# Carried sums inside the gather's block, dense groups beside level 2, dst rows and dst node data in other places

**Profiler page.** The page is one execution under the profiler, slowest core; times in us unless marked ns, Lnnn a source line. Parts: engine busy times, 40 slices in busy tenths (PEclk is TensorE's granted clock), DMA queues, the critical chain, the costliest instruction groups (busy, mean ns, idle before and its releaser), DMA issues. The chain is left out here.

```text
span 4375.8 us, 68892 instructions
## 1 busy us (share of the span) xinstructions
PE 3299.8 (75%) x24692; PEld 2919.9 (67%) x24692; DVE 2811.5 (64%) x3569; ACT 2416.0 (55%) x3788; POOL 2403.9 (55%) x2125
## 2 busy tenths in 40 slices
PE   6969858885888867787785867688778869688552
PEld 5967747774777757676685766676557758677452
DVE  6969848885688846686682229587228848587431
ACT  0048748885788847575572223576347734487210
POOL 5757768884566513774126740675027710577376
PEclk9979979997999979898897889899889979899775
DMA  2343339984454457553876859553765549654441
GB/s 72 94 130 91 86 100 305 301 294 171 129 147 147 128 159 216 181 193 116 241 220 197 252 176 324 178 193 133 225 206 189 176 133 322 201 194 160 148 147 60
DMA packets 676501, 780.42 MB, mean 178 GB/s; under 512 B 73823, under 2 KB 529201, under 8 KB 676280
## 3 DMA queue, kind: packets, MB, share of 16 engines
q1 hardware_dynamic: 597144, 668.03, 47.7%
q0 software_dynamic: 62720, 101.20, 9.2%
q10 hardware_dynamic: 16416, 8.26, 0.6%
HBM read 467.64 MB, written 312.10 MB: 178 GB/s over the span
## 5 line engine op out<-in xcount | busy, mean ns | idle before, releaser
L1247 POOL DMA_INDIRECT ring<-level,idx_lvl x784 | 874.0, 1115 | 870.0 <-POOLq L164 632.1
L264 PE MATMUL psum<-center,buf 128*128 128x128 f32 x5880 | 753.8, 285 | 134.0 <-DVE buf L392 74.1
L264 PEld LDWEIGHTS psum<-center,buf 128*128 128x128 f32 x5880 | 713.6, 198 | 208.3 <-DVE buf L392 101.3
L255 PE MATMUL psum<-ident,buf 128*128 128x128 f32 x4312 | 589.5, 286 | 339.4 <-DVE buf L392 142.2
L398 DVE TENSOR_REDUCE small<-buf 128x7 f32<-128x896 f32 x560 | 601.6, 1081 | 329.7 <-ACT buf L331 283.5
L255 PEld LDWEIGHTS psum<-ident,buf 128*128 128x128 f32 x4312 | 501.7, 147 | 397.2 <-DVE buf L392 145.5
L359 ACT ACTIVATE buf<-psum,cols 128x896 f32<-128x896 f32 x560 | 597.8, 1096 | 140.0 <-PE psum L255 139.9
L392 DVE TENSOR_TENSOR buf<-psum,small 128x896 f32<-128x896 f32 x448 | 479.1, 1084 | 82.3 <-ACT small L351 80.5
L331 ACT ACTIVATE buf<-psum 128x896 f32<-128x896 f32 x420 | 386.2, 920 | 244.7 <-PE psum L264 239.3
L419 DVE SCALAR_TENSOR_TENSOR buf<-buf 128x896 f32<-128x896 f32 x252 | 274.6, 1094 | 166.3 <-ACT buf L359 165.8
L1808 DVE TENSOR_TENSOR buf<-psum,extra 128x896 f32<-128x896 f32 x168 | 182.5, 1086 | 260.9 <-PE psum L1683 143.8
(11 more groups left out here) (198 smaller groups left out, 6405.6 us busy)
## 6 DMA issues: line engine op xcount, KB each, us to landing
level<-buf SPq DMA_DIRECT2D x280, 448.0 KB, 4.7
extra<-sums SPq DMA_DIRECT2D x168, 448.0 KB, 4.3
buf<-level SPq DMA_DIRECT2D x168, 448.0 KB
sums<-extra SPq DMA_DIRECT2D x140, 448.0 KB
buf<-in_x_dram SPq DMA_DIRECT2D x112, 448.0 KB, 4.0
out_dram<-buf SPq DMA_DIRECT2D x112, 448.0 KB, 2.5
extra<-match SPq DMA_DIRECT2D x101, 448.0 KB, 5.4
ring<-match SPq DMA_DIRECT2D x39, 448.0 KB, 5.1
```

What stands on the lines that cost most here:

```text
L255: mm = pe.transpose(ps(j)[:, t * P:(t + 1) * P], B(j, k)[:, t * P:(t + 1) * P], self.ident)
L264: mm = pe.matmul(ps(j)[:, at], B(j, k)[:, at], m, start=not bias, stop=not bias or last_of_bank(t))
L1247: pool.indirect_dma_start(out=rows[IN[j]][:, k * P:(k + 1) * P], out_offset=None, in_=table, in_offset=bass.IndirectOffsetOnAxis(ap=idx_lv ...
```

**Old kernel.**

| what | value |
|---|---|
| time, median of 3 | 4369.16 us (4368.28 to 4378.69) |
| profiled execution | 4377.65 us, its span 4375.8 us |
| granted clock, mean | 0.903 |
| TensorE busy | 3299.8 us, 75% of the span |
| VectorE busy | 2811.5 us, 64% |
| ScalarE busy | 2416.0 us, 55% |
| GpSimd busy | 2403.9 us, 55% |
| DMA moved | 780.42 MB, mean 178 GB/s |

**Computes.**

```python
x = _layernorm(x + L0(x))   # two layers: elu(layernorm(h + segment_sum(norm * h[src], dst)))
x = _layernorm(x + L1(x))   # relu(segment_sum(relu(obj[src] + rel(edge_attr) + obj[dst]), dst))
x = _layernorm(x + L2(x))   # two sage layers: h @ W_self.T + mean(h[src]) @ W_neigh.T + b, relu between
x = _layernorm(x + L3(x))   # segment_sum(x[src] / sqrt(deg[src] * deg[dst]), dst)
```

**Patch.**

- The first block keeps 12 of its 20 dense groups. Its GpSimd gathers the src rows (196 asks of 128 rows) and their node data (196); the dst rows (196) are no longer fetched there. A source group has six asks where it had eight, and 224 asks stand ahead of the first one where 364 did.
- The dst rows are gathered beside level 0, in the place of the dst node data, and stored two groups later.
- The dst node data is fetched by GpSimd in the update blocks of levels 2, 3 and 4, and light_weights, which needs it, runs after level 4.
- sum_relational becomes relational_beside_dense: 28 edge groups in two buffers, and eight dense groups in the other two, in four unrolled iterations.
- carry_sums, a block of its own, becomes the stages carry1 to carry5 in the gather's block. The last of its subtractions, whose result nothing read, is gone.
- The plans have new times; those of the blocks beside the other levels move by small amounts.

```diff
+RELATIONAL_DENSE = 8
+DST_INFO = {2: (0, 66), 3: (66, 130), 4: (130, 196)}
...
-        DENSE_IT = 5
+        DENSE_IT = 3
-        assert (DENSE_IT + sum(n for n, _ in BESIDE.values())) * US == DENSE
+        assert (DENSE_IT + sum(n for n, _ in BESIDE.values())) * US + RELATIONAL_DENSE == DENSE
...
-            EARLY = 18
+            EARLY = 20
...
-                    if it == 0:
-                        for p in range(RING):
-                            sp.wait_ge(rows_out[p], 16 * (NG // RING))
+                    sp.wait_ge(rows_out[j], 16 * (it + 1))
...
-                        for n in stores_after(US * it + j, US * it + j + 1):
-                            store_ring(sp, n)
...
-                ROWS_D, INFO = ET, 2 * ET
+                for g in range(NG):
+                    wait(pool, rows_out[g % RING], 16 * (g // RING))
+                    for k in range(G):
+                        t = g * G + k
+                        pool.indirect_dma_start(
+                            out=ring(g)[:, k * P:(k + 1) * P], out_offset=None, in_=x,
+                            in_offset=bass.IndirectOffsetOnAxis(ap=idx_src[:, t:t + 1], axis=0),
+                        ).then_inc(rows_in[g % RING], 16)
+                pool.wait_ge(node_out, 16)
 
                 def ask(lo, hi):
-                    for q in range(lo, min(hi, 3 * ET)):
-                        t = q % ET
-                        if ROWS_D <= q < INFO:
-                            if q == ROWS_D:
-                                pool.wait_ge(node_out, 16)
-                            pool.indirect_dma_start(
-                                out=info_flat[:, t, :], out_offset=None, in_=node_dram,
-                                in_offset=bass.IndirectOffsetOnAxis(ap=idx_node[:, t:t + 1], axis=0),
-                            ).then_inc(info_in, 16)
-                        else:
-                            n, ids = (t // G, idx_src) if q < ROWS_D else (NG + t // G, idx_dst)
-                            if t % G == 0:
-                                wait(pool, rows_out[n % RING], 16 * (n // RING))
-                            pool.indirect_dma_start(
-                                out=ring(n)[:, (t % G) * P:(t % G + 1) * P], out_offset=None, in_=x,
-                                in_offset=bass.IndirectOffsetOnAxis(ap=ids[:, t:t + 1], axis=0),
-                            ).then_inc(rows_in[n % RING], 16)
-
-                FIRST = 3 * ET - 8 * NG
+                    for t in range(lo, min(hi, ET)):
+                        pool.indirect_dma_start(
+                            out=info_flat[:, t, :], out_offset=None, in_=node_dram,
+                            in_offset=bass.IndirectOffsetOnAxis(ap=idx_node[:, t:t + 1], axis=0),
+                        ).then_inc(info_in, 16)
+
+                EACH = 6
+                FIRST = ET - EACH * NG
                 ask(0, FIRST)
 
                 def source(stage, it, j):
                     if stage[:-1] == "ask":
-                        k = FIRST + 8 * (US * it + j)
-                        ask(*((k, k + 3), (k + 3, k + 6), (k + 6, k + 8))[int(stage[-1])])
+                        k = FIRST + EACH * (US * it + j) + 2 * int(stage[-1])
+                        ask(k, k + 2)
...
-                sum_relational(nc, locals(), level, tables[level], dst_tables[level])
-            carry_sums(nc, locals(), level)
+                relational_beside_dense(nc, locals(), level, tables[level], dst_tables[level])
             update_rows(nc, locals(), level, dst_tables)
-            if level == 0:
+            if level == 4:
...
+        carry = Carry(nc, env, sem, ctx, level)
...
+            def keep(n):
+
+                sp.wait_ge(fetched[n % 3], 16 * G * (n // 3 + 1))
+                sp.dma_start(edge_rows(env["dst_x"], n), wide(ring[:, 5 + n % 3, :])).then_inc(fetched_out[n % 3], 16)
...
+                        if not (first(it) and j < 2):
+                            keep(n - 2)
...
+                elif stage == "carry5" and is_last(it, N_IT):
+                    carry.store(sp)
...
+                    wait(pool, fetched_out[n % 3], 16 * (n // 3))
                     for k in range(G):
-                        t = ET + n * G + k
+                        t = n * G + k
                         pool.indirect_dma_start(
-                            out=info_flat[:, t, :], out_offset=None, in_=env["node_dram"],
-                            in_offset=bass.IndirectOffsetOnAxis(ap=idx_node[:, t:t + 1], axis=0),
-                        ).then_inc(info_in, 16)
+                            out=ring[:, 5 + n % 3, k * P:(k + 1) * P], out_offset=None, in_=env["x"],
+                            in_offset=bass.IndirectOffsetOnAxis(ap=env["idx_dst"][:, t:t + 1], axis=0),
+                        ).then_inc(fetched[n % 3], 16)
...
+                elif stage == "carry1":
+                    if is_last(it, N_IT):
+                        carry.turn(pe, taken, NG)
+                elif stage == "carry3":
+                    if is_last(it, N_IT):
+                        carry.reached(pe)
...
+                elif stage == "carry2":
+                    if is_last(it, N_IT):
+                        carry.keep(dve)
+                elif stage == "carry4":
+                    if is_last(it, N_IT):
+                        carry.divide(dve)
...
+def relational_beside_dense(nc, env, level, table, dst_table):
...
+    N_IT, SLOTS, EDGES = 4, 2, 7
+    assert N_IT * EDGES == NG and N_IT * SLOTS == RELATIONAL_DENSE
+    edge_stages = dict.fromkeys(("eload", "egather", "ejoin", "eturn_z", "ecopy_z", "eturn_a", "ecopy_a", "emessage",
+                                 "erelu", "esum", "ecopy", "eends"), EDGES)
+    edge_stages.update(dict.fromkeys(("carry1", "carry2", "carry3", "carry4", "carry5"), 1))
+    PLAN = Plan(RELATIONAL_PLAN, slots=[0, 500], others=edge_stages)
+    base = (env["DENSE_IT"] + sum(n for l, (n, _) in BESIDE.items() if l < level)) * US
...
+                if stage == "eload":
+                    wait(sp, joined, n - 1)
+                    sp.dma_start(wide(B(b, 3)), edge_rows(dst_table, n)).then_inc(more_in[b], 16)
+                    wait(sp, a_turned, n - 1)
+                    sp.dma_start(wide(B(b, 4))[:, 0:G - 1, :],
+                                 edge_attr[bass.ds(n * GW, GW - P), :].rearrange("(k p) d -> p k d", p=P)
+                                 ).then_inc(more_in[b], 16)
...
+            for n in range(NG):
+                wait(pool, z_turned, n - 1)
                 for k in range(G):
-                    t = g * G + k
+                    t = n * G + k
                     pool.indirect_dma_start(
-                        out=B(j, 1)[:, k * P:(k + 1) * P], out_offset=None, in_=table,
+                        out=B(n % 2, 1)[:, k * P:(k + 1) * P], out_offset=None, in_=table,
...
+                if stage == "eturn_z":
+                    pe.wait_ge(joined, n + 1)
+                    wait(pe, copied, n - 1)
                     for k in range(G):
+                        mm = pe.transpose(ps(b)[:, k * P:(k + 1) * P], B(b, 1)[:, k * P:(k + 1) * P], ident[:, :])
+                    mm.then_inc(z_turned, 1)
+                elif stage == "eturn_a":
+                    pe.wait_ge(z_kept, n + 1)
+                    pe.wait_ge(more_in[b], 48 * (n // 2 + 1))
                     for k in range(G):
+                        mm = pe.transpose(ps(b)[:, k * P:(k + 1) * P], B(b, 4)[:, k * P:(k + 1) * P], ident[:, :])
+                    mm.then_inc(a_turned, 1)
...
+    def turn(self, pe, taken, count):
+        HB = self.HB
+        pe.wait_ge(taken, count)
+        for s in range(2):
+            for b in range(2):
+                mm = pe.matmul(self.place[0][:, (2 * s + b) * P:(2 * s + b + 1) * P],
+                               self.ends[:, b * HB:(b + 1) * HB, 1 - s], self.turned_by[:, :], start=True, stop=True)
+        mm.then_inc(self.turned, 1)
+
+    def keep(self, dve):
+        dve.wait_ge(self.turned, 1)
+        dve.tensor_copy(self.rows, self.place[0]).then_inc(self.by_tile, 1)
+
+    def reached(self, pe):
+        HB = self.HB
+        pe.wait_ge(self.by_tile, 1)
+        for s in range(2):
+            for tb in range(2):
+                for b in range(2):
+                    mm = pe.matmul(self.place[1][:, (2 * s + tb) * P:(2 * s + tb + 1) * P],
+                                   self.reach[:, s, b, tb * HB:(tb + 1) * HB],
+                                   self.rows[:, (2 * s + b) * P:(2 * s + b + 1) * P], start=(b == 0), stop=(b == 1))
+        mm.then_inc(self.carried, 1)
+
+    def divide(self, dve):
+        dve.wait_ge(self.carried, 1)
+        for k in range(3):
+            left = self.place[1] if k == 0 else self.rest
+            if k:
+                dve.wait_ge(self.split, 2 * k)
+            dve.tensor_copy(self.parts[:, k, :], left).then_inc(self.split, 1)
+            if k < 2:
+                dve.wait_ge(self.split, 2 * k + 1)
```

(261 more changed lines are left out.)

56 lines of the change are left out of this document (5 added, 51 removed), and 29 rows, old and new, of tables (BESIDE_PLANS, RELATIONAL_PLAN).

**Forecast.** The prediction took the kernel as a row of blocks with barriers between, so every block counts, and summed 4369 - 168 - 90 + 71 + 10 = 4192 us. It forecast 4190 us, between 4140 and 4240.

**Effect.** New time over old: 0.9552, so faster.

The kernel after takes 4175.12 us, median of 4 runs (4170.52 to 4192.46), against 4373.92 us before in the same comparison: a ratio of 0.9552, 95% interval 0.9519 to 0.9585. The forecast was 4190 us, between 4140 and 4240.

A forecast was written before the change was run, and what follows sets the result against it.

The forecast's parts named there:

- First block: First block: fewer dense groups, no wait of TensorE for GpSimd and faster source groups together save 168 us.
- The faster source groups: First block's source stretch: with six asks a group takes near 14.7 us instead of 15.7, saving 28 us over 28 groups.
- the 104 us: First block's dense stretch: at 13.0 us a group, eight fewer dense groups save 104 us.
- the 36: First block, before the source groups: with 224 asks ahead, TensorE's 34 us wait for GpSimd should vanish, saving 36 us.
- Carried sums: Ends of the six gather blocks: 15.1 us each would run while the dense chain drains, saving 90 us.
- Level 2: Level 2's block: TensorE becomes the limit, about 352 us against some 281 us, adding 71 us.
- Level 0: Level 0's block: dst rows replace as many asks and DMA has room; plus 10 us together with the updates' node data.
- Node data of dst in updates 2 to 4: Updates 2 to 4: uses an idle GpSimd but fuller DMA rings; plus 10 us together with level 0's dst rows.

**Why the forecast was right in sum, and where its terms missed.**

The change takes 4.5% off: 4373.9 to 4175.1 us. The main cause is in the first block, which fell from 1079.3 to 903.0 us while level 2's block, which took over eight dense groups, grew by 42 us; the second is the carried sums, which no longer have blocks of their own (85 to 95 us). The first block's gain is a product of two edits and not of one. Ahead of the source groups GpSimd's queue had 364 gather requests (372 by the trace up to its first addition for a source group), each 1.25 us or more behind the one before, so that addition came only at 576 us, and TensorE stood waiting for it.

With the eight dense groups moved away alone, TensorE, VectorE and ScalarE stood still for 107 us in front of that queue. The addition came at 537 us; 22 of these 39 us go to two more groups of src rows stored ahead, which that kernel needed too. The first block lost 37.7 us, level 2's gained 42.4, and the kernel took 4379.5 us, a ratio to before of 1.0013. The kernel before with only the two earlier stores had 0.9963, so that the moved groups by themselves lost some 22 us. With the requests cut to 224 ahead and six per source group, but the dense groups in their old place, the first block lost 64.4 us. With both it lost 176.3 us, 74 more than the two losses together. The kernel with the dense groups in their old place took 4264.3 us, and the kernel after 4175.1, so there the moved groups are worth 89 us (14 to 15 of it the carried sums of level 2, which were back in a block of their own in that run).

The terms, one by one, as forecast and as the traces and runs have them:

- **First block, forecast minus 168, measured minus 176.3.** The reasoning held. The eight dense groups gave 111.9 us (forecast 104). The first source addition came 40 us earlier with the dense groups in their old place (forecast 36, though the wait that it read was 34): TensorE's wait for GpSimd ended, and 8 us are a dense stretch that starts earlier. The faster source groups gave 22 us (forecast 28; 14.65 us a group, forecast 14.7, but the first four groups, still mixed with dense ones, kept their pace), and the end of the block 2 us more. Eight requests a group gave 15.65 us with either number of dense groups, six gave 14.65 with either, and GpSimd, which had hardly waited for an engine before, now waits 1.4 us for VectorE in each group. The eight and the six differ in bytes too (DMA busy 0.88 and 0.71), which no run separates. What the forecast didn't say is that the 104 us depended on the 36: it added them as if each stood alone.
- **Carried sums, forecast minus 90, measured minus 85 to 95.** With the sums put back in blocks of their own, the kernel after took 4269.8 us, 95 us more; its six gather blocks grew by 85 us in sum. The forecast's 15.1 us, read from one level's trace and multiplied by six, was a sound estimate.
- **Level 2, forecast plus 71, measured plus 42.4.** The block of edges with eight dense groups takes 319.8 us, and without them, and without its old carry block, took 277.4 (forecast some 281). This term was mis-sized: the forecast's 352 us for the block came from 0.13 us a matmul record, TensorE 90% busy, and 15 us of ramp on top. The trace has 2368 records with TensorE busy for 286 us, 0.121 us each, where the forecast had 303 us for nearly as many; at 90% busy that is 19 us of the block. And TensorE is busy for 90% of the whole block, ramps included (98% in the 210 us of its middle), so the 15 us for a ramp were counted twice. Why two chains in one block leave so little idle in the middle was not tried.
- **Level 0, forecast as part of plus 10, measured plus 37.7 us.** This step missed. The forecast looked only at what the dst rows add to DMA, and passed over the plan beside this level, whose numbers moved by a few thousandths. That put ScalarE's relu behind three steps of other groups, two squares and the logarithm and exponential of a norm. The matmul that reuses the part of PSUM that relu reads waited up to 2 us in every dense group, 44 us in 400. With relu due at 1003 instead of 1027, ahead of the three, the block took 494.2 us instead of 524.9 and the kernel 4149.6 us; a dense group took 15.8 us again, as before, and not 17.0.
- **Node data of dst in updates 2 to 4, the other part of plus 10.** Updates 2 and 3 grew by 1.4 and 1.2 us; update 4 by 5.2 while update 0 lost 3.2, since the small block of light_weights moved from one to the other. So 64 to 66 requests cost 1 to 2 us in each of three updates whose GpSimd had nothing to do, though DMA was busy for 0.98, 0.88 and all of the time there. The Trainium skill says in GPSIMD Engine Reference, section Key points, that GpSimd is the only engine for gathering DMAs, and in the traces here all 1960 indirect transfers of each kernel are GpSimd's rows. In this case GpSimd's queue was the resource to plan by, and such requests were cheapest in blocks where GpSimd was idle.
- **Levels 1, 3, 4 and 5 beyond their carried sums, no term in the forecast, measured minus 17 us in sum.** Their blocks fell by 73 us, and putting the carried sums back returned 56. The new plans beside these levels are the likely reason, and the cause stays open: they were not tried alone, and blocks of the same code differ by up to 4 us between traces.

The errors of levels 0 and 2, 28 us each way, cancelled by luck. The kernel saved 199 us where the forecast had 177; the other 22 us are mostly the first block's 8 and the 17 beside levels 1, 3, 4 and 5. So the sum was close not because all steps were right.

One reading of the profile deserves care. In the stretch where GpSimd held everything up, the three others had no work and GpSimd itself was busy for only 78.9 of 107 us. A request is shown as 0.94 us and the next starts 1.25 us after it, so a busy share of three quarters was a full queue. The Trainium skill says in Perfetto Trace Analysis, section DMA Instruction — SWDGE (GPSIMD), that such an instruction's reported end is when its descriptors have been written, not when the data has moved. The trace agrees: the gathers of dst rows beside level 0 in the kernel after are shown as 0.94 us each (median), and their data landed 3.0 us after issue (median), at the earliest 2.4.

```profile
L1253 POOL DMA_INDIRECT ring<-in_x_dram,idx_dst x196: 940/944/1839, 903.7 to 1373.9; - x196
...
DMA to landing us min/median/max: 2.4/3.0/6.9
```

**What to carry to other kernels.**

Before moving work out of a stretch, find every engine that must be through a queue before the stretch can end, and ask whether it would still be there after the move: TensorE's wait for GpSimd was 34 us before and became 113 us when the dense work in front of it was taken away. Of the requests ahead of the first step that others wait for, leave only as many as the queue gets through in time, and put the rest beside it or into a block where the queue is idle: with 224 ahead instead of 364 GpSimd was done 76 us early. And when only due times change in a plan, compare the cyclic order per engine, not the numbers: relu moved behind three other steps on ScalarE cost 31 us, because TensorE needed the part of PSUM that relu reads.

**What the runs showed of the hardware that was not expected.**

The counting loop at the start, the same code in all kernels, ran at two speeds. The windows 100:200 of before and of after:

```profile
100.00:200.00 100.00, 100.00 (x867) 90.13 (x865) 100.00 (x433) 0.00 (x0) 78.05 (x73) 1.00 0.35 93
```
```profile
100.00:200.00 100.00, 100.00 (x919) 99.98 (x918) 100.00 (x455) 0.00 (x0) 77.15 (x76) 1.00 0.37 100
```

VectorE and TensorE are both shown as full in both, and which of them sets the pace the profile does not tell. VectorE has 433 instructions in one and 455 in the other, TensorE 867 and 919. The row of VectorE's second comparison has a longest time of 520 ns before and 279 ns after:

```profile
L1015 DVE TENSOR_SCALAR onehot<-iota_h,hilo x216: 267/273/520, 100.1 to 199.6; 128x256 f16<-128x256 f16 x108
```
```profile
L1011 DVE TENSOR_SCALAR onehot<-iota_h,hilo x227: 267/272/279, 100.1 to 199.6; 128x256 f16<-128x256 f16 x114
```

The dense stretch starts 8 us earlier (TensorE's first matmul of it at 243.7 against 252.1 us). The kernel with only two more early stores has the slow form, every kernel with other code in the first block the fast one. What in the program decides it stays open.
